# The last attention's weighed factors as rows in four groups of 32 columns

**Profile.** The page is one execution under the profiler, slowest core; times in us unless marked ns, Lnnn a source line. Parts: engine busy times, 40 slices in busy tenths (PEclk is TensorE's granted clock), DMA queues, the critical chain, the costliest instruction groups (busy, mean ns, idle before and its releaser), DMA issues. The chain is left out here.

```text
span 3133.2 us, 86263 instructions
## 1 busy us (share of the span) xinstructions
PE 2991.8 (95%) x32716; PEld 2141.1 (68%) x32716; DVE 2398.5 (77%) x4933; ACT 2047.6 (65%) x3749; POOL 1556.2 (50%) x1869
## 2 busy tenths in 40 slices
PE   7999999999999699999999799999999999999996
PEld 4666666666666378888878466666666666666665
DVE  5999999999998578888888666666666666666653
ACT  6888888888888366777766345555555555555553
POOL 6777777777777366676666322222222222222211
PEclk9999999999999699999999899999999999999996
DMA  3111111111110122122212100000000000000000
GB/s 86 36 36 36 36 36 36 36 36 36 36 36 26 59 72 64 56 64 64 61 59 80 44 19 30 24 26 32 32 32 32 32 32 32 32 25 23 18 17 28
DMA packets 91900, 124.99 MB, mean 40 GB/s; under 512 B 31938, under 2 KB 41826, under 8 KB 91106
## 3 DMA queue, kind: packets, MB, share of 16 engines
q1 hardware_dynamic: 91490, 119.49, 11.8%
HBM read 69.12 MB, written 50.33 MB: 38 GB/s over the span
## 5 line engine op out<-in xcount | busy, mean ns | idle before, releaser
L526 ACT ACTIVATE a_e<-a_scores_ps,pre_mul_score 128x1024 f32<-128x1024 f32 x512 | 575.1, 1123 | 142.8 <-PE a_scores_ps L329 142.6
L714 DVE TENSOR_TENSOR a_p<-a_e,a_spread_ps 128x1024 uint8<-128x1024 f32 x512 | 597.4, 1208 | 84.9 <-PE a_spread_ps L356 84.9
L792 POOL TENSOR_TENSOR a_folded<-a_e 128x512 f32<-128x512 f32 x384 | 480.5, 1273 | 78.0 <-DVE a_z L702 53.7
L1955 ACT ACTIVATE ff_gate<-ff_g_ps,last_bias_g 128x512 f32<-128x512 f32 x256 | 175.6, 686 | 428.0 <-PE ff_g_ps L140 423.5
L2014 DVE SCALAR_TENSOR_TENSOR ff_u<-ff_a_ps,last_bias_a,ff_gate 128x512 f32<-128x512 f32 x256 | 190.9, 746 | 324.9 <-PE ff_a_ps L140 229.1
L1247 ACT ACTIVATE a_e<-a_scores_ps,pre_mul_score 128x512 f32<-128x512 f32 x320 | 214.6, 691 | 151.1 <-PE a_scores_ps L1119 146.3
L140 PE MATMUL ff_out_ps<-last_w_hi,ff_u_hi 128*128 128x256 f16 x1024 | 279.9, 273 | 0.0
L140 PE MATMUL ff_out_ps<-last_w_lo,ff_u_hi 128*128 128x256 f16 x1024 | 279.8, 273 | 0.0
L140 PE MATMUL ff_out_ps<-last_w_hi,ff_u_lo 128*128 128x256 f16 x1024 | 279.7, 273 | 0.0
L2268 POOL TENSOR_TENSOR ff_rstd<-ff_var_eps,last_half_power 128x4 f32<-128x4 f32 x32 | 32.3, 1008 | 446.3 <-DVE ff_var_eps L2000 425.9
L1382 DVE TENSOR_TENSOR a_p<-a_e,a_spread_ps 128x512 uint8<-128x512 f32 x320 | 213.6, 686 | 30.8 <-PE a_spread_ps L1168 30.5
(11 more groups left out here) (314 smaller groups left out, 8520.3 us busy)
## 6 DMA issues: line engine op xcount, KB each, us to landing
a_xs<-x_dram SPq DMA_DIRECT2D x64, 256.0 KB, 2.8
x<-a_y SPq DMA_DIRECT2D x64, 256.0 KB, 2.8
a_x_ring<-x SPq DMA_DIRECT2D x64, 256.0 KB, 2.7
x<-a_x_ring SPq DMA_DIRECT2D x64, 256.0 KB, 2.8
last_x<-x SPq DMA_DIRECT2D x32, 512.0 KB, 3.7
out_dram<-ff_z_wide SPq DMA_DIRECT2D x32, 512.0 KB, 2.8
a_ctx<-ctx_turned_dram SPq DMA_DIRECT2D x64, 77.0 KB, 2.6
ff_ctx<-ctx_dram SPq DMA_DIRECT2D x32, 154.0 KB
```

The lines of the kernel that those rows point to most:

```text
L526: nc.scalar.activation(e[:, j % 2, u], scores_ps, ACT.Exp, scale=score_mul[:, 0:1]).then_inc(s["exp_out"], 1)
L714: nc.vector.tensor_tensor(p_bytes[u], e[:, j % 2, u], spread_ps[u % 2][:].unsqueeze(2).to_broadcast([P, HU, TT, N]), ALU.mult).then_inc(s[ ...
L792: nc.gpsimd.tensor_tensor(folded[:, u], e[:, j % 2, u, :, 0], e[:, j % 2, u, :, 1], ALU.add).then_inc(s["fold_out"], 1)
L1955: nc.scalar.activation(gate[:, f % 2], g_ps[f % 2][:], ACT.Gelu, bias=bias_g[:, f:f + 1], scale=1.0 / (SZ * SW)).then_inc(s["gate_out"], 1)
```

**Starting point.**

| what | value |
|---|---|
| time of the profiled execution | 3134.96 us |
| its span | 3133.2 us |
| mean granted TensorE clock | 0.978 |
| PE busy | 2991.8 us (95%) |
| PE weight load busy | 2141.1 us (68%) |
| DVE busy | 2398.5 us (77%) |
| ACT busy | 2047.6 us (65%) |
| POOL busy | 1556.2 us (50%) |

**Task.**

```python
x.shape == (64, 256, 256); ctx_1024.shape == (64, 77, 256)
norm_X = _layernorm(ctx_1024, norm1_w, norm1_b)
norm_F_L = _layernorm(L0_output, norm2_w, norm2_b)
attended = _attention(norm_F_L, norm_X, norm_X, scale)
h = gelu(attended @ fc1_w.T + fc1_b)                # 4 numbers for a token
cross_attended = h @ fc2_w.T + fc2_b
norm_cross = _layernorm(cross_attended, norm3_w, norm3_b)
self_attended = _attention(norm_cross, norm_cross, norm_cross, scale)
skip_connect = cross_attended + gamma1 * self_attended
return norm_F_L + gamma2 * skip_connect
```

**Change tried.** The streamed stage now makes `u6` the stationary side, 32 columns wide and in three copies scaled by 1/32 (`u6x`), and lets the turned probabilities move. There are four groups of 32 columns, one for each sequence of the pair and each half of its keys; each writes its own 32 partitions of `au_ps`, with 256 tokens as columns. `h5`, multiplied by the undivided softmax sum, is added into the same rows by products with the identity. The rows come out turned: `turn_h5` and its copy are gone, ScalarE makes a float16 copy, and one VectorE operation makes `au_all`, in which the rows marked in `low_rows` hold the low parts. `result` multiplies all 128 rows by a new `back_b`, which holds `back` in the rows that fit, zero elsewhere; the division by the sum follows on VectorE in `result_of`. `share_h5` on GpSimd prepares the `h5` side, and `inverses4` goes from slice 7 to slice 5. During the cross attention, 18 small DMAs place `back`'s parts instead of two. The holds on `small_ps` are renamed accordingly, and the sets and constants of the new tiles are added.

```diff
+PART = 1.0 / 32.0
...
+    def placements(self):
+        R, RU = self.R, self.RU
+        places = []
+        for g in range(4):
+            rows = [(0, self.back_hi[32:32 + RU]), (RU, self.back_lo[32:32 + RU]), (2 * RU, self.back_hi[32:32 + RU]), (3 * RU, self.back_hi[0:R])]
+            if g % 2 == 0:
+                rows.append((3 * RU + R, self.back_lo[0:R]))
+            places += [(self.back_b[32 * g + row:32 * g + row + tile.shape[0], g // 2], tile) for row, tile in rows]
+        return places
...
-                    if t == 58:
+                    if 36 <= t < 36 + len(placements):
                         sp.wait_ge(q["back_lo_out"], 1)
-                        sp.dma_start(last.back_all[8:8 + R], last.back_lo[0:R]).then_inc(q["back_placed"], 16)
-                        sp.dma_start(last.back_all[40:40 + RU], last.back_lo[32:32 + RU]).then_inc(q["back_placed"], 16)
+                        sp.dma_start(*placements[t - 36]).then_inc(q["back_placed"], 16)
...
+        part_total4 = sc.sb("part_total4", [P, L])
+        u6x = sc.sb("u6x", [P, L, 32])
+        h5_total = sc.sb("h5_total", [P, L, R])
+        h5x = sc.sb("h5x", [P, L, 2, 32], F16)
+        au_hi = sc.sb("au_hi", [P, N], F16)
+        au_all = sc.sb("au_all", [P, N], F16)
...
-        au_ps = small_ps[:, 384:384 + L * 8].rearrange("p (i r) -> p i r", i=L)
+        au_ps = small_ps[:, 0:N]
...
                 def attended(p):
                     pe.wait_ge(s["probs4_t_out"], PB * (p + 1))
+                    pe.wait_ge(s["u6x_out"], p + 1)
+                    pe.wait_ge(s["h5x_hi_out"], p + 1)
+                    pe.wait_ge(s["h5x_lo_out"], p + 1)
                     hold(pe, s["probs_t_out"], min(p + 2, S))
-                    hold(pe, s["au_out"], p)
-                    for i in range(L):
-                        b, tt = i // TT, i % TT
-                        for tk in range(TT):
-                            ins = nc.tensor.matmul(au_ps[:, i, :], probs4_t[:, b, tk, tt * P:(tt + 1) * P], u6[:, TT * b + tk, :], start=tk == 0, stop=tk == TT - 1)
+                    hold(pe, s["au_all_out"], p)
+                    groups = [(slice(64 * b + 32 * part, 64 * b + 32 * part + 32), b, part) for b in range(PB) for part in range(TT)]
+                    for rows, b, part in groups:
+                        nc.tensor.matmul(au_ps[rows], u6x[:, TT * b + part, :], probs4_t[:, b, part, :], start=True, stop=False)
+                    for tt in range(TT):
+                        for rows, b, part in groups:
+                            ins = nc.tensor.matmul(au_ps[rows, tt * P:(tt + 1) * P], h5x[:, TT * b + tt, part, :], ident16[:], start=False, stop=tt == TT - 1)
                     ins.then_inc(s["au_done"], 1)
-                def turn_h5(p):
-                    hold(pe, s["hidden_out"], min(p + 2, S))
-                    pe.wait_ge(s["au_hi_out"], p + 1)
-                    pe.wait_ge(s["au_lo_out"], p + 1)
-                    hold(pe, s["h5t_out"], p)
-                    for i in range(L):
-                        ins = nc.tensor.transpose(h5t_ps[:, i, :], h5_stage[:, i].rearrange("p h r -> p (h r)"), ident16[:])
-                    ins.then_inc(s["h5t_done"], 1)
                 def result(p):
-                    pe.wait_ge(s["h5t_out"], p + 1)
+                    pe.wait_ge(s["au_all_out"], p + 1)
                     for b in range(PB):
                         for tt in range(TT):
-                            i = TT * b + tt
-                            ins = nc.tensor.matmul(out4_ps[b][:, tt, :], h5t[:, i, :], back_all[:], start=True, stop=True)
+                            ins = nc.tensor.matmul(out4_ps[b][:, tt, :], au_all[:, tt * P:(tt + 1) * P], back_b[:, b, :], start=True, stop=True)
                         ins.then_inc(s["result_done"], 1)
...
-                def copy_h5t(p):
-                    act.wait_ge(s["h5t_done"], p + 1)
-                    hold(act, s["result_done"], PB * p)
-                    nc.scalar.activation(h5t[:], h5t_ps, ACT.Copy).then_inc(s["h5t_out"], 1)
+                def high_au(p):
+                    act.wait_ge(s["au_done"], p + 1)
+                    hold(act, s["au_all_out"], p)
+                    hold(act, s["hidden_out"], min(p + 2, S))
+                    nc.scalar.activation(au_hi[:], au_ps, ACT.Copy).then_inc(s["au_hi_out"], 1)
...
+                        if f == 0 and far:
+                            high_au(t - 4)
+                        if f == 1 and mid:
+                            gelu(t - 3)
...
+                    thrice = u6x[:, :, 0:3 * RU].rearrange("p i (c r) -> p i c r", c=3)
+                    nc.vector.tensor_scalar(thrice, u6[:, :, 0:RU].unsqueeze(2).to_broadcast([P, L, 3, RU]), PART, None, ALU.mult).then_inc(s["u6x_out"], 1)
...
                 def inverses4(p):
                     dve.wait_ge(s["probs4_out"], L * (p + 1))
-                    hold(dve, s["au_out"], p)
-                    nc.vector.reciprocal(inv_total4[:], total4[:]).then_inc(s["inv4_out"], 1)
-                def attended_of(p):
-                    dve.wait_ge(s["inv4_out"], p + 1)
+                    hold(dve, s["h5_total_out"], p)
+                    nc.vector.tensor_scalar(part_total4[:], total4[:], PART, None, ALU.mult).then_inc(s["part_out"], 1)
+                    dve.wait_ge(s["part_out"], p + 1)
+                    hold(dve, s["result_out"], PB * p)
+                    nc.vector.reciprocal(inv_total4[:], part_total4[:]).then_inc(s["inv4_out"], 1)
+                def low_au(p):
                     dve.wait_ge(s["au_done"], p + 1)
-                    hold(dve, s["au_lo_out"], p)
-                    nc.vector.tensor_tensor(au[:], au_ps[:, :, 0:RU], inv_total4[:].unsqueeze(2).to_broadcast([P, L, RU]), ALU.mult).then_inc(s["au_out"], 1)
-                    dve.wait_ge(s["au_out"], p + 1)
-                    hold(dve, s["h5t_done"], p)
-                    twice = h5_stage[:, :, 0, 32:48].rearrange("p i (c r) -> p i c r", c=2)[:, :, :, 0:RU]
-                    nc.vector.tensor_copy(twice, au[:].unsqueeze(2).to_broadcast([P, L, 2, RU])).then_inc(s["au_hi_out"], 1)
                     dve.wait_ge(s["au_hi_out"], p + 1)
-                    nc.vector.tensor_tensor(h5_stage[:, :, 1, 32:32 + RU], au[:], h5_stage[:, :, 0, 32:32 + RU], ALU.subtract).then_inc(s["au_lo_out"], 1)
+                    hold(dve, s["result_done"], PB * p)
+                    nc.vector.scalar_tensor_tensor(out=au_all[:], in0=au_hi[:], scalar=low_rows[:, 0:1], in1=au_ps, op0=ALU.mult,
+                                                   op1=ALU.add).then_inc(s["au_all_out"], 1)
                 def result_of(p):
                     dve.wait_ge(s["z3_wide_out"], p + 1)
+                    dve.wait_ge(s["inv4_out"], p + 1)
                     for b in range(PB):
                         dve.wait_ge(s["result_done"], PB * p + b + 1)
-                        nc.vector.tensor_tensor(z3_wide[:, p % 4, b], turn_ps[b][:], z3_wide[:, p % 4, b], ALU.add).then_inc(s["result_out"], 1)
+                        for tt in range(TT):
+                            y = z3_wide[:, p % 4, b, tt * D:(tt + 1) * D]
+                            ins = nc.vector.scalar_tensor_tensor(out=y, in0=out4_ps[b][:, tt, :], scalar=inv_total4[:, TT * b + tt:TT * b + tt + 1], in1=y,
+                                                                 op0=ALU.mult, op1=ALU.add)
+                        ins.then_inc(s["result_out"], 1)
...
+                        if f == 5:
+                            if of(t + 2):
+                                moments_of(t + 2)
+                            if mid:
+                                inverses4(t - 3)
...
+                def share_h5(p):
+                    pool.wait_ge(s["gelu_out"], p + 1)
+                    pool.wait_ge(s["part_out"], p + 1)
+                    hold(pool, s["h5x_lo_out"], p)
+                    nc.gpsimd.tensor_tensor(h5_total[:], h5[:], part_total4[:].unsqueeze(2).to_broadcast([P, L, R]), ALU.mult).then_inc(s["h5_total_out"], 1)
+                    pool.wait_ge(s["h5_total_out"], p + 1)
+                    hold(pool, s["au_done"], p)
+                    twice = h5x[:, :, 0, 3 * RU:3 * RU + 2 * R].rearrange("p i (c r) -> p i c r", c=2)
+                    nc.gpsimd.tensor_copy(twice, h5_total[:].unsqueeze(2).to_broadcast([P, L, 2, R])).then_inc(s["h5x_hi_out"], 1)
+                    pool.wait_ge(s["h5x_hi_out"], p + 1)
+                    nc.gpsimd.tensor_tensor(h5x[:, :, 1, 3 * RU:3 * RU + R], h5_total[:], h5x[:, :, 0, 3 * RU:3 * RU + R], ALU.subtract).then_inc(s["h5x_lo_out"], 1)
...
+                    if of(t - 3):
+                        share_h5(t - 3)
+                    if of(t + 2):
+                        n = t + 2
...
+    out["low_rows"] = -1.0 * ((r >= 2 * (HB + 2)) & (r < 3 * (HB + 2)))[:, None]
```

(66 more changed lines are left out.)

**Outcome.** Run time went down by 1.2%.

The changed kernel takes 3098.7 us, the median of four runs (3093.73 to 3101.2), where the kernel before takes 3137.94 us (four runs). The ratio is 0.9879, with a 95% interval of 0.9866 to 0.9892, or about 38 us less.

The account below looks back on a forecast made before the run. The prediction took TensorE to bound the streamed stage: 2.01 us removed and about 0.9 us added per step save 1.1 us, over 32 steps 36 us. It forecast 3102 us, with a range of 3088 to 3122 us.

Parts of the forecast that it names:

- TensorE sets the pace, so what it is spared comes off the time.: Streamed stage: the chain of waits runs over TensorE alone, 41.04 us a step; savings count unless another engine becomes the limit.
- 2.01 us are removed in each step.: TensorE, each streamed step: 16 weighing records of 1.79 us and four transposes of 0.22 us go away.
- About 0.9 us are added: TensorE, each streamed step: eight float32 records at 0.080 us and eight float16 products at 0.03 us, by first-stage prices.
- 32 x 1.1 = 36 us.: Streamed stage: each of 32 steps saves 1.1 us, so the whole stage gets 36 us shorter.
- The other engines have room; VectorE gets some 0.6 us a step more.: Streamed stage: VectorE idles some 10 us a step before its gated product, which leaves room for 0.6 us net added.
- The way to the other side: Streamed stage: column groups follow one another, adding 2.2 us for 2.01, and VectorE delays the value banks; about 3148 us.

**Why the prediction was right.**

The main cause of the gain is that the new weighing products run side by side in four groups of 32 columns of the array. In a stage where TensorE never idles (1000.00 us busy of 1000 in both profiles), each step became 1.24 us shorter: 2.01 us of work were taken away and 0.78 us put in. With the same products, same shapes and same order, but all weighing products in one group of 32 columns (and the h5 products, the products with the identity that add `h5`, in a second), the kernel took 3130.7 us, 32 us more than the 3098.7 us of the changed kernel and 0.9988 of the kernel before it was measured beside. With the weighing at the full width of 128 columns it took 3144.8 us, 1.0032 of the kernel before. So the exchange of the stationary and the moving side and the loss of the turning step bring nothing, or next to it, by themselves; the overlap brings the rest.

In the kernel with one group the weighing products share not only 32 columns of the array but also the place in PSUM that they write. That the place is what keeps them apart is unlikely by another line of the changed kernel:

```profile
2484.30 0.34 PE ff_small_ps L1801 x4
2484.64 1.40 PE ff_g_ps L141 x6
```

L1801 turns four float16 tiles with a stationary side of 64 columns, the same 64 each time, into four different places. They take 0.34 us, and the four of 128 columns in the kernel before took 0.22 us: different places alone bring no overlap. That no run gave the weighing products one group and different places is an open end.

- "TensorE sets the pace, so what it is spared comes off the time." Held. Seven kernels (before, changed, and five variants of the changed one), with steps between 39.69 and 41.18 us, gave times and ratios in the same order as the steps.
- "2.01 us are removed in each step." Held; the chain of waits of the kernel before shows it directly: 16 weighing records of 1.79 us and four transposes of 0.22 us.
- "About 0.9 us are added", by what column groups cost in the first stage (0.040 us for a float32 record of 128 columns, 0.051 us for a float16 record of 256). Measured 0.78 us: 0.57 for the weighing, 0.11 for h5 and 0.10 on the gate products behind. The weighing, put at 0.64 us, was a little high: in the chain its 0.57 us are 0.071 us a record, and with the weighing issued twice eight further records cost 0.43 us, 0.054 us each. The h5 products, put at 0.24 us, took half as much. The 0.10 us behind were not in the sum.
- "32 x 1.1 = 36 us." The size came out at 38 us by the ratio (39.2 us between the medians), from two errors against each other. A step saves 1.24 us, but only 28 of the 32 last attentions stand in steps that the feed-forward products fill: 34.7 us. The last four run while the pipeline empties, where other engines' waits count too and what follows the last gate became 2.0 us shorter in the profiled executions. So the multiplication by 32 was a step with a wrong reason, and that it came near in number was luck. The profiled executions differ by 34.6 us, some 4 us less than the medians; that gap lies within the spread of single executions (3135.3 to 3143.1 us before, 3093.7 to 3101.2 us after).
- "The other engines have room; VectorE gets some 0.6 us a step more." VectorE's busy time was 678.80 us in 24.4 steps and 717.43 us in 25.1, 27.9 and 28.6 us a step: 0.7 us more. It went into idle time (246.8 to 232.7 us before its gated product). The ScalarE copy (0.38 us) and VectorE's subtraction (0.48 us) of the weighed rows fit before the result's product: in the chain it stands right behind the second layer's 24 products, without a wait.
- The way to the other side, groups that follow one another, was put at 3148 us with VectorE's waits. Two kernels come near that case. With the weighing at the full width a step has 1.83 us of weighing, 0.23 us of h5 products and 0.10 us behind, 2.16 us for the 2.01 us removed, and the kernel took 3144.8 us; with one group for the weighing it has 1.84 and 0.10 us, and the kernel took 3130.7 us. Steps of 41.18 and 40.96 us are what these TensorE terms alone give, so VectorE added nothing in them and 3144.8 us lies near 3148 us partly by luck. In the changed kernel VectorE's wait for the exponentials in slice 5 came once between 2000 and 3000 us, with 1.8 us.

That later products can run beside earlier ones when they need other columns was also seen in the kernel with one group for each kind: the h5 products were issued behind the weighing, in a group of their own, and stand between its records, and both took 1.84 us together.

The Trainium skill, in "TensorEngine Tiling (Array Packing)", section "Theoretical Speedup", puts a small dimension of up to 32 at up to fourfold. The runs here agree: a further set of eight records in four groups cost 0.054 us a record, where 256 float32 columns alone take 0.22 us; from one group of columns for the weighing to two and four, weighing and h5 together took 1.84, 1.21 and 0.68 us. The same page says under "Key Properties" that a change of the tiling mode drains the engine. Each kernel here with such groups shows 1.40 us for the gate products behind them, where 1.29 us is usual, and so do the gate products behind the four transposes of 64 columns, in the kernel before too; that a drain is what costs the 0.1 us was not tested.

**What to carry to other kernels.**

Where one side of a small product has only a few columns, make it the stationary side and give independent products different groups of 32 columns; the exchange without the groups gained nothing here, so look in the trace whether busy time divided by count falls well below the mean of one. Ask first whether TensorE is the engine that sets the step, and count the steps that it fills apart from those in which the pipeline fills and empties. A price taken from grouped products in another stage of the same kernel was 12% high for the float32 products and twice too high for the float16 ones.

**What was not expected of the hardware.**

- Products issued later fill free groups by themselves: eight h5 products in a group of their own added nothing visible to eight weighing records in another (1.84 us for both, 1.83 us for the weighing alone at full width).
- A set of narrow products has a price at its start and one behind it. The first set in four groups costs 0.14 us more than a further one (0.57 and 0.43 us); the h5 products take 0.23 us behind a weighing 128 columns wide and 0.11 us behind one of 32; four float16 transposes of 64 columns take 0.34 us and of 128 columns 0.22 us. The six gate products behind such a set take 1.40 us instead of 1.29 us. So small sets of grouped products pay part of their gain back.
- At the end of the changed kernel TensorE is busy for 15.8 and 13.5 us of two stretches of 20 us, and the granted clock falls from 0.91 over 0.68 to 0.50 of 2.4 GHz, the lower level (3060 to 3080 us). The last two sets of weighing products in four groups take 1.01 and 1.08 us there, and at the full width, at a granted clock of 0.53 and 0.50, 3.51 and 3.78 us. That is 3.5 times as long; at the full clock 1.83 us stand against 0.57 us, 3.2 times. The overlap holds at either level of the clock.

The last in the chains of waits of the changed kernel, and of the one with the full width:

```profile
3068.04 1.01 PE ff_small_ps L1832 x8
...
3083.45 1.08 PE ff_small_ps L1832 x8
3084.53 0.23 PE ff_small_ps L1835 x8
```

```profile
3106.52 3.51 PE ff_small_ps L1834 x8
...
3124.45 3.78 PE ff_small_ps L1834 x8
```
